# Self-attention in a three-stage kernel: q and k turned as fp32, split into high and low on leaving PSUM, and scores by 64-row matmuls

**Profile.** The page is one execution under the profiler, slowest core; times in us unless marked ns, Lnnn a source line. Parts: engine busy times, 40 slices in busy tenths (PEclk is TensorE's granted clock), DMA queues, the critical chain, the costliest instruction groups (busy, mean ns, idle before and its releaser), DMA issues. The chain is left out here.

```text
span 523.6 us, 9062 instructions; the slowest of 8 cores (516.2 to 523.6 us)
## 1 busy us (share of the span) xinstructions
PE 404.7 (77%) x3262; PEld 267.4 (51%) x3262; DVE 375.7 (72%) x753; ACT 291.9 (56%) x758; POOL 244.8 (47%) x243
## 2 busy tenths in 40 slices
PE   1477897879998899988986752786767756598994
PEld 0124464545655556555754521454534545477883
DVE  4568778877688876877577647789876996875442
ACT  3362587764678644777564025554665548646442
POOL 1073437742467334763315461754675465133442
PEclk9986999989999899999999885788988888999997
DMA  8706221202220020000000073110223051000000
GB/s 242 218 34 139 66 49 55 61 25 61 62 63 22 2 100 24 22 2 9 2 0 1 0 141 108 32 50 11 49 59 76 23 158 31 2 12 1 1 21 20
DMA packets 18972, 26.90 MB, mean 51 GB/s; under 512 B 2800, under 2 KB 13520, under 8 KB 18656
## 3 DMA queue, kind: packets, MB, share of 16 engines
q1 hardware_dynamic: 18928, 26.33, 18.7%
HBM read 24.52 MB, written 1.80 MB: 50 GB/s over the span
## 5 line engine op out<-in xcount | busy, mean ns | idle before, releaser
L830 PE MATMUL proj<-wkv_hl,c_hl 128*128 128x512 f16 x384 | 97.0, 397 | 10.9 <-DVE a_rot_q L795 3.5
L445 ACT ACTIVATE k_sq<-bridge 128x128 f16<-128x128 f32 x128 | 38.0, 300 | 52.4 <-DVE bridge L587 52.4
L830 PEld LDWEIGHTS proj<-wkv_hl,c_hl 128*128 128x128 f16 x384 | 37.3, 101 | 52.6 <-issue 14.9
L405 POOL TENSOR_TENSOR p_f<-p_f,p_scl 128x1028 f32<-128x1028 f32 x16 | 40.6, 2538 | 44.2 <-DVE p_scl L709 44.2
L1462 PE MATMUL a_proj<-a_wqkv,nT 128*128 128x512 f16 x126 | 36.6, 443 | 11.7 <-DVE nT L1415 9.4
L515 ACT ACTIVATE p_f<-s_n,s_min 128x257 f32<-128x257 f32 x64 | 32.0, 501 | 7.5 <-DVE s_min L686 7.5
L1842 POOL TENSOR_TENSOR m_h<-m_hf,m_h 128x512 f16<-128x512 f32 x18 | 21.9, 1214 | 27.4 <-ACT m_h L1864 27.4
L1160 POOL TENSOR_TENSOR a_s<-a_s,a_pscl 128x512 f32<-128x512 f32 x8 | 9.1, 1141 | 52.7 <-DVE a_pscl L1402 52.7
L374 POOL TENSOR_SCALAR k_ms<-k_ss 128x8 f32<-128x8 f32 x16 | 3.1, 196 | 63.7 <-ACT k_sq L445 63.6
L830 PE MATMUL proj<-wq_hl,nT 128*128 128x512 f16 x96 | 24.6, 408 | 10.3 <-DVE wq_hl L151 5.3
L880 PE MATMUL score<-kT,qT 128*128 128x257 f16 x192 | 26.9, 276 | 6.7 <-DVE s_min L686 6.4
(11 more groups left out here) (288 smaller groups left out, 1113.4 us busy)
## 6 DMA issues: line engine op xcount, KB each, us to landing
c_in<-in_ctx SPq DMA_DIRECT2D x16, 256.0 KB, 3.1
w_stage<-in_a_Wqkv SPq DMA_DIRECT2D x6, 512.0 KB, 5.0
w_stage<-in_Wo SPq DMA_DIRECT2D x4, 512.0 KB, 5.6
w_stage<-in_a_Wo SPq DMA_DIRECT2D x4, 512.0 KB, 8.0
a_v<-v_rows SPq DMA_DIRECT2D x32, 64.0 KB, 2.1
w_stage<-in_Wq SPq DMA_DIRECT2D x3, 512.0 KB, 7.8
biases<-in_bq SPq DMA_DIRECT2D x1, 1024.0 KB, 12.6
biases<-in_a_b SPq DMA_DIRECT2D x1, 1024.0 KB, 6.4
```

Of the source, the lines that this page charges most:

```text
L405: pool.tensor_tensor(p_f[:], p_f[:], p_scl[:].unsqueeze(2).broadcast_to([P, XKV, SE]), ALU.mult).then_inc(p_nd, 1)
L445: act.activation(k_sq[:, c, k * XD:(k + 1) * XD], k_b[:, c, k * XD:(k + 1) * XD], ACT.Square, accum_out=k_ss[:, c * XKV + k:c * XKV + k + ...
L830: ins = pe.matmul(out[0:a.shape[-1], 0:b.shape[-1]], a, b, start=(n == 0), stop=(n == len(terms) - 1))
```

**Timings so far.**

| | us |
|---|---|
| time, median of 3 runs | 525.89 (524.62 to 551.39) |
| profiled execution, its own time | 525.3 |
| span of its slowest core | 523.6 |
| TensorE matmul busy in the span | 404.7 (77%) |
| VectorE busy | 375.7 (72%) |
| ScalarE busy | 291.9 (56%) |
| GpSimd busy | 244.8 (47%) |

**Computes.**

```python
q = apply_rope((x @ Wq.T + bq).reshape(B, S, 32, 64).transpose(0, 2, 1, 3))
k = apply_rope((x @ Wk.T + bk).reshape(B, S, 8, 64).transpose(0, 2, 1, 3))
v = (x @ Wv.T + bv).reshape(B, S, 8, 64).transpose(0, 2, 1, 3)
scores = einsum('bkgsd,bktd->bkgst', q.reshape(B, 8, 4, S, 64), k) * 64 ** -0.5
scores = scores * key_weights.reshape(1, 8, 4, 1, 1)
a = softmax(where(tril, scores, -inf), axis=-1)
o = einsum('bkgst,bktd->bkgsd', a, v)
return merge_heads(o) @ Wo.T + bo
```

**Patch.** Q and k stay fp32 after the rotation. TensorE turns them as fp32, two heads to a 128-column block (2 blocks of k, 8 of q, against 8 and 16 of fp16); ScalarE writes the high part from PSUM and VectorE subtracts it from PSUM for the low part. The conversions and subtractions ahead of the turn are gone on ScalarE, VectorE and GpSimd. The two heads of a pair lie on partitions 0 to 63 and 64 to 127, so a score is three 64-row matmuls (high x high, high x low, low x high; low x low is no longer computed), and the two heads of a pair write to different banks. On VectorE the key's low part stands ahead of the weight pieces, and Q's low part ahead of the key's rope products. The columns of Wq, its bias and the key weights are put in pair order on the host.

```diff
 # GpSimd
-                    wait(pool, q_lo, u - 1)
+                    if has(u - 2):
+                        pool.wait_ge(t_fill, turns.filled(u - 2, 0, "Q1"))
...
-                if has(t + 1):
-                    u = t + 1
-                    pool.wait_ge(q_hi, u + 1)
-                    pool.tensor_tensor(q_hl[u % 2][:, :, 1, :], flat(qk_c[u % 2][:, 0:UH]), q_hl[u % 2][:, :, 0, :], ALU.subtract).then_inc(q_lo, 1)
 # ScalarE
-                    read_turned(t, "K", kT[u % 2][:].rearrange("p n k m -> p (n k m)"))
+                    act.wait_ge(t_fill, turns.filled(t, 0, "K"))
+                    act.activation(kT[u % 2][:, 0].rearrange("p k m -> p (k m)"), as_f32(bank_t[turns.bank(t, 0, "K")])[:, 0:UP * P],
+                                   ACT.Copy).then_inc(k_hi, 1)
...
-                    act.wait_ge(t_fill, turns.filled(t, 0, "Q1"))
...
-                    act.activation(qT[u % 2][:, 2], src[:, 0], ACT.Copy)
-                    act.activation(qT[u % 2][:, 3], src[:, 1], ACT.Copy).then_inc(t_read_act, 1)
+                    for n in range(UP):
+                        act.wait_ge(t_fill, turns.filled(t, 0, f"Q{n}"))
+                        act.activation(qT[u % 2][:, 0, n], as_f32(bank_t[turns.bank(t, 0, f"Q{n}")]).rearrange("p (g b s) -> p b g s", g=AG, b=BT),
+                                       ACT.Copy).then_inc(q_hi, 1)
...
-                    for n in range(2):
-                        act.activation(k_hl[u % 2][:, :, 0, n, :], flat(qk_c[u % 2][:, UH:]), ACT.Copy).then_inc(k_hi, 1)
...
-                    act.activation(q_hl[u % 2][:, :, 0, :], flat(qk_c[u % 2][:, 0:UH]), ACT.Copy).then_inc(q_hi, 1)
 # VectorE: after the biases of M0 and M1, ahead of the weight pieces
+                    dve.wait_ge(k_hi, u + 1)
+                    dve.tensor_tensor(kT[u % 2][:, 1].rearrange("p k m -> p (k m)"), as_f32(bank_t[turns.bank(t, 0, "K")])[:, 0:UP * P],
+                                      kT[u % 2][:, 0].rearrange("p k m -> p (k m)"), ALU.subtract).then_inc(t_read, 1)
 # VectorE: after the bias of M2, ahead of the key's rope products
+                    for n in range(UP):
+                        dve.wait_ge(q_hi, UP * u + n + 1)
+                        dve.tensor_tensor(qT[u % 2][:, 1, n], as_f32(bank_t[turns.bank(t, 0, f"Q{n}")]).rearrange("p (g b s) -> p b g s", g=AG, b=BT),
+                                          qT[u % 2][:, 0, n], ALU.subtract).then_inc(t_read, 1)
 # VectorE: after the key's rope products
-                    dve.tensor_copy(qT[u % 2][:, 0], src[:, 0])
-                    dve.tensor_copy(qT[u % 2][:, 1], src[:, 1]).then_inc(t_read, 1)
...
-                        ins = dve.tensor_tensor(k_hl[u % 2][:, :, 1, n, :], flat(qk_c[u % 2][:, UH:]), k_hl[u % 2][:, :, 0, 0, :], ALU.subtract)
 # TensorE
+            def turn_f32(t, name, u, heads):
+
+                out = as_f32(bank_t[take(turns, t, name, T_READ)])
+                for n, h in enumerate(range(heads.start, heads.stop, 2)):
+                    ins = pe.transpose(out[:, n * P:(n + 1) * P], qk_c[u % 2][:, h:h + 2].rearrange("p h a f -> p (h a f)"), w["ident32"][:])
+                ins.then_inc(t_fill, 1)
...
-                    pe.wait_ge(k_lo, u + 1)
-                    turn(t, "K", [k_hl[u % 2][:, k, n].rearrange("p l d -> p (l d)") for n in range(2) for k in range(UK)])
+                    wait(pe, rot_done, u)
+                    turn_f32(t, "K", u, slice(UH, UH + UK))
...
-                    pe.wait_ge(q_lo, u + 1)
-                    for n in range(2):
-                        turn(t, f"Q{n}", [q_hl[u % 2][:, h].rearrange("p l d -> p (l d)") for h in range(8 * n, 8 * n + 8)])
+                    for n in range(UP):
+                        turn_f32(t, f"Q{n}", u, slice(2 * AG * n, 2 * AG * (n + 1)))
...
-                    for k in range(UK):
-                        for b in range(BT):
-                            for n in range(2):
-                                ins = pe.matmul(bank_s[u % 2][:, k, b, :], qT[u % 2][:, k, b].rearrange("p g s -> p (g s)"),
-                                                kT[u % 2][:, n, k, b * S:(b + 1) * S], start=False, stop=(n == 1), skip_group_check=True)
+                    for e in range(2):
+                        pe.matmul(bank_s[:, e, u % 2], w["ident_b"][:], w["causal"][:].unsqueeze(1).broadcast_to([P, UP * BT, S]),
+                                  start=True, stop=False, skip_group_check=True)
+                    for b in range(BT):
+                        for kp in range(UP):
+                            for x, z in ((0, 0), (0, 1), (1, 0)):
+                                for e in range(2):
+                                    of = slice(e * AD, (e + 1) * AD)
+                                    ins = pe.matmul(bank_s[:, e, u % 2, kp * BT + b, :], qT[u % 2][of, x, kp, b].rearrange("p g s -> p (g s)"),
+                                                    kT[u % 2][of, z, kp, b * S:(b + 1) * S], start=False, stop=(x == 1), skip_group_check=True)
```

More of the change, by code:

```diff
@@ L1019, in self_attention @@
         bank_t, bank_m = ps("a_turn", [P, 1024], F16), ps("a_proj", [P, 512])
-        bank_s, bank_o = ps("a_score", [P, UK, BT, S]), ps("a_sum", [P, BT, AG * S])
+        bank_s = ctx.enter_context(nc.psum_tensor("a_score", [P, 2, 2, UP * BT, S], F32))
+        bank_o = ps("a_sum", [P, BT, AG * S])
         n_st, n_ag, n_r = sb("a_st", [P, 6]), sb("a_ag", [P, 2]), sb("a_r", [P, 2])
@@ L1025, in self_attention @@
                           for n, ap in zip(("a_qk1", "a_qkc1", "a_qks1"), bridged(w["bridge"])))
-        q_hl, k_hl = two("a_qhl", [P, UH, 2, AD], F16), two("a_khl", [P, UK, 2, 2, AD], F16)
         v_f = [w["b"][:, AQKV + n * UV:AQKV + (n + 1) * UV] for n in range(2)]
         v_hl, v4 = two("a_vhl", [P, 2, UV], F16), two("a_v4", [P, BT, UV], F16)
-        qT, kT = two("a_qT", [P, UK, BT, AG, S], F16), two("a_kT", [P, 2, UK, P], F16)
+        qT, kT = two("a_qT", [P, 2, UP, BT, AG, S], F16), two("a_kT", [P, 2, UP, P], F16)
         s_f = two("a_s", [P, UK * BT, S])
@@ L1038, in self_attention @@
         n_hi, k_hi, q_hi, v_hi, exp_done, p_hi, o_hi = (sem(n) for n in ("n_hi", "k_hi", "q_hi", "v_hi", "exp_done", "p_hi", "o_hi"))
-        n_rs, n_lo, k_lo, q_lo, c_done, p_nd, p_lo, p_lo2 = (sem(n) for n in ("n_rs", "n_lo", "k_lo", "q_lo", "c_done", "p_nd", "p_lo", "p_lo2"))
+        n_rs, n_lo, c_done, p_nd, p_lo, p_lo2 = (sem(n) for n in ("n_rs", "n_lo", "c_done", "p_nd", "p_lo", "p_lo2"))
         n_msd, n_xd, v_lo, rot_done, s_maxd, s_sub, p_invd = (sem(n) for n in ("n_msd", "n_xd", "v_lo", "rot_done", "s_maxd", "s_sub", "p_invd"))
@@ L1050, in self_attention @@
         flat = lambda ap: ap.rearrange("p h a f -> p h (a f)")
+        by_bank = lambda ap: ap.rearrange("p (e n) -> p e n", e=2)
         def order_t(t, i):
@@ L1064, in self_attention @@
         T_READ = {"act": t_read_act, "dve": t_read}
-        turns = BankCount(order_t, units, 1, 2, emptier=lambda name: "dve" if name in ("Q0", "X", "FX") else "act")
+        turns = BankCount(order_t, units, 1, 2, emptier=lambda name: "dve" if name in ("K", "Q0", "Q1", "X", "FX") else "act")
+        as_f32 = lambda bank: bank[:].bitcast(F32)
         projs = BankCount(order_m, units, 1, 2)
@@ L1210, in tile @@
                     u = t
-                    act.wait_ge(t_fill, turns.filled(t, 0, "Q1"))
-                    src = bank_t[turns.bank(t, 0, "Q1")][:].rearrange("p (k g b s) -> p k b g s", k=2, g=AG, b=BT)
-                    act.activation(qT[u % 2][:, 2], src[:, 0], ACT.Copy)
-                    act.activation(qT[u % 2][:, 3], src[:, 1], ACT.Copy).then_inc(t_read_act, 1)
+                    for n in range(UP):
+                        act.wait_ge(t_fill, turns.filled(t, 0, f"Q{n}"))
+                        act.activation(qT[u % 2][:, 0, n], as_f32(bank_t[turns.bank(t, 0, f"Q{n}")]).rearrange("p (g b s) -> p b g s", g=AG, b=BT),
+                                       ACT.Copy).then_inc(q_hi, 1)
                 if has(t - 1):
@@ L1240, in tile @@
                     act.activation(s_f[u % 2][:], s_f[u % 2][:], ACT.Exp).then_inc(exp_done, 1)
-                if has(t + 1):
-                    u = t + 1
-                    wait(act, rot_done, u)
-                    for n in range(2):
-                        act.activation(k_hl[u % 2][:, :, 0, n, :], flat(qk_c[u % 2][:, UH:]), ACT.Copy).then_inc(k_hi, 1)
-                if has(t + 1):
-                    u = t + 1
-                    wait(act, rot_done, u)
-                    act.activation(q_hl[u % 2][:, :, 0, :], flat(qk_c[u % 2][:, 0:UH]), ACT.Copy).then_inc(q_hi, 1)
                 if has(t):
@@ L1300, in tile @@
                         bias_out(t, c, q_cols[:, 512 * c:512 * (c + 1)], slice(0, 512)).then_inc(m_read, 1)
+                if has(t):
+                    u = t
+                    dve.wait_ge(k_hi, u + 1)
```

(46 more changed lines are left out.)

**Predicted.** No engine is full; one loop through all engines binds the units, with VectorE limiting between last projection and row-maximum. About -0.5 us in collided units, +1 in others, and +1 in the first two sum to +1: 526.9 us, range 518 to 534.

**Outcome.** New time over old: 1.006, so slower.

The changed kernel takes 528.48 us, median of 9 runs (526.77 to 535.89), against 525.89 before (523.94 to 551.39, 9 runs): the ratio is 1.006, 95% interval 1.0043 to 1.0077, or 3.2 us. It is slower by little, but clearly. Some executions, as that of 535.89 us, run with a lower granted clock on one die (0.85 to 0.90 on cores 0 to 3, against 0.91 to 0.93 on the others) and take longer; ratios leave them out, and the profile of the last experiment, taken in such an execution, is read on its undisturbed cores 0 to 3.

What follows compares the result with a forecast made beforehand.

Steps and rivals of the forecast that it cites:

- No change beyond 2%, 526.9 us, +1 us: Whole kernel: from 525.9 to 526.9 us, +1 us over eight units; chance of staying within 2% 0.86.
- The limiting piece ends at VectorE, and the scores hide behind other work: From last projection to row-maximum: VectorE is the limit; after the change the scores hide behind the key's rope products.
- Turning fp32 costs nothing more: TensorE's turns of Q and k: fp32 turns take 0.13 us each, eight take 1.1 us, no added cost.
- GpSimd, freed of a subtraction, starts some 2 us earlier, so the later rope products run alone: Before the row-maximum: rope products take an estimated 0.9 us alone, instead of 2.45 with the product that follows them.
- -0.5 us where they collided, +1 where they did not: Last projection to row-maximum: about -0.5 us in units where rope and GpSimd products collided before, +1 in the others.
- The key's low part costs +1 in the first two units: Ahead of the weight pieces: VectorE waits for ScalarE before the key's low part, +1 us in the first two units.
- The strongest way to slower, pieces and products colliding in every unit, 538 us: Pieces still meet GpSimd's earlier products, every unit pays about 1.5 us, 538 us; slower by over 2% had chance 0.07.

Runs made afterwards that it cites:

- the last experiment: Changed kernel, but in steps 2, 4 and 6 ScalarE copies the key's high part ahead of the last copy of the previous unit's weights; 525.17 us, ratio 0.9994 to before.

**Why the prediction held, and which steps of it failed.**

A step's head is here the stretch from the row-maximum of the step before to v's bias, the last projection leaving PSUM; its tail runs from there to its own row-maximum. The changed kernel took 528.48 us, 1.006 of before, or 3.2 us more.

The main cause is the place of the key's low part. With that subtraction left out the changed kernel took 7.1 us less; left out of the kernel before, it changed nothing (ratio 0.9994, 0.9981 to 1.0007). In its new place VectorE stands idle for ScalarE's copy of the high part, and behind it the weight pieces (parts of later weights that VectorE splits) start later and meet GpSimd's products. In step 6, one of the two with two such pieces, this is plain: VectorE waits 1.18 us, the pieces take 4.85 us in place of 4.1 to 4.6, and the head is 1.35 us longer. The wait matters by that meeting: in a run where GpSimd's products came 0.3 us later on four cores, the pieces started no earlier, but took 2.8 us, and the head was 11.6 us in place of 13.65. With ScalarE's copy moved into an earlier gap in three of eight steps the kernel took 525.17 us, 0.9994 of before (0.9978 to 1.0009). Of what the three heads gained by it on four cores (0.7, 1.4 and 2.2 us) half lies in steps 2 and 4, which the change had hardly made slower, so not each term of the loss is undone.

The second cause is the meeting of the key's rope products (its rotation on VectorE) with a GpSimd product in steps 1 and 3. There GpSimd first takes the root of the next normalisation; with that root put behind the product, the ratio fell to 1.0026. The two causes together are more than the loss, since four other tails gained 5.3 us. How much of either passes through TensorE's clock is not separated.

- *No change beyond 2%, 526.9 us, +1 us.* It came out at 528.48, +3.2 by the ratio. The direction and the size of the whole were right; that they came so close is in part luck, as tails 5.3 us shorter stand against tails 4.1 and heads 2.6 longer.
- *The limiting piece ends at VectorE, and the scores hide behind other work.* Right. The 48 score matmuls take 0.76 to 0.83 us and end before VectorE has finished the output's low part in steps 1 to 6.
- *Turning fp32 costs nothing more.* Right at the full clock: eight turns take 1.04 us, sixteen fp16 turns took 1.06.
- *GpSimd, freed of a subtraction, starts some 2 us earlier, so the later rope products run alone.* Right in outcome in steps 2, 4, 5 and 6, and only in part for this reason. The product came earlier against v's bias by 1.0, 1.2, 0.4 and 4.8 us. Averaged over these steps and all cores, the rope products took 2.96 us before and 0.51 after; with them put ahead of Q's low part again they took 2.37, with a GpSimd subtraction put back 1.08. So the 2 us that Q's low part moves them did more than GpSimd's earlier start, and both were needed. The kernel with the subtraction put back took 529.5 us, ratio 1.0078.
- *-0.5 us where they collided, +1 where they did not.* Missed in size on both sides: -1.1 to -1.5 in steps 2, 4, 5 and 6, and +2.0 in steps 1 and 3. The gain was taken from one core of one step, where the collided products took 2.04 us; the mean of the four steps is 2.96. In steps 1 and 3 GpSimd's product queues behind a root that waits for VectorE's statistics, and the later rope products run into it: 1.86 us in place of 0.49. The prediction had no collision there; without it, with the root behind the product, these tails are 0.7 us longer than before.
- *The key's low part costs +1 in the first two units.* The wait and its place were right, the term was mis-sized: +0.6 to the first maximum and +1.0 in step 1 as said, but also +1.35 in step 6, which has two weight pieces too. Without the low part all six heads were shorter, by 6.2 us in sum, and the first maximum came 1.1 earlier.
- *The strongest way to slower, pieces and products colliding in every unit, 538 us.* It came in part. The two pieces of step 1 took 4.1 to 4.4 us in place of 3.4, those of step 6 4.85 in place of 4.1 to 4.6; the single pieces took less than before and VectorE waited for TensorE behind them.

TensorE's clock is part of the loss, but not the whole. The mean granted clock of the cores fell from 0.925 to 0.915. In steps 2 to 5 of the changed kernel a head is 0.9 to 1.7 us longer on a core whose projection falls to the lower level of 1.2 GHz: in step 3 it is 12.85 us on four cores and 11.17 on the other four. Averaged over the eight cores and summed over these steps, such excesses make 2.2 us in the changed kernel's profiled execution and 0.6 in that of before. In step 6 of this kernel they make nothing: the first two projections took 2.8 us on two cores and 4.05 on six, and all heads are 13.65. The lower clock also takes part of a gain back: with the rope products of steps 1 and 3 freed, those tails were 2.8 us shorter, and 1.8 arrived, while the last projection of step 2 ran at the lower level on seven of eight cores. What made the clock fall in one step and not in another is not shown.

**What to carry to other kernels.**

Work that moves from ahead of a turn to the exit from PSUM takes its hand-over along: when one engine writes the high part and another subtracts the low part, the second waits in its own program order, and everything behind it waits too. Before, this wait stood at the end of VectorE's step and cost nothing that could be measured; ahead of the weight pieces the same subtraction cost 7.1 us. Put the first engine's copy into the gap that lies before it, and look for it step by step: the head that lost most for it, 1.35 us, had two weight pieces behind a copy that came a few instructions too late. Take the size of a collision from all cores and steps, not from one: here the one row read was the mildest. When a block is moved to escape a collision, list for every kind of step what the other engine runs at the new place; a rare step with one extra tiny instruction can turn the gain around.

**What the runs showed of the hardware.**

Key rope products of VectorE (two SBUF operands) took 0.48 us alone and 1.86 beside a GpSimd product of fp32; Q's low part, which reads PSUM and one SBUF tile, took 1.29 in step 3 beside that product and 1.29 in step 4, where it ran nearly alone. In three meetings the rope products ended 0.35 us after the product, whenever they had begun: at 377.57 against 377.22 us in step 3, at 411.65 against 411.30 with a GpSimd subtraction put back, and at 424.86 against 424.51 with the rope products ahead of Q's low part. What these meetings cost is the rest of the product. The Trainium skill, GPSIMD Engine Reference, section Specifications, says that GpSimd shares its SBUF interfaces with VectorE and contends with VectorE instructions of two SBUF inputs or of a two-port mode; the trace agrees.

48 score matmuls of 64 rows took 0.77 us at the full clock, 16 ns each, against 0.95 us for 32 of 128 rows, 30 ns each, though there are half again as many. The Trainium skill, TensorEngine Tiling (Array Packing), section Overview, says that tiles of the array are independent and a contraction of at most 64 may run up to twice as fast; the ratio of 1.9 agrees.

The clock can hide a gain. In step 3 of the changed kernel twelve projection matmuls took 2.76 us on four cores, at the upper level of 2.4 GHz, and about 4.45 on the other four, where the granted clock fell to the lower level of 1.2 within the first 0.8 us. On core 2 the Wo matmuls ahead of them ran at the upper level (2.78 us) and TensorE then idled 2.41 us; on core 3 Wo ran partly at the lower level (4.27 us), TensorE idled 0.92, and the projections were fast. On these cores the low stretch cost nothing under Wo and 1.7 us under the projections.
